# Self-attention in pairs of steps, with the transposes of both items ahead of both output products on TensorE

### What does this kernel compute?

```python
def _L0_attn_ref(hidden_states, q_w, kr_w, down_w, upk_w, upv_w, o_w):
    q = (hidden_states @ q_w.T).reshape(b, s, NH, HD).transpose(0, 2, 1, 3)
    k_r = hidden_states @ kr_w.T
    ...  # rotary positions on q and on the rotary part of k
    c_kv = hidden_states @ down_w.T
    k_c = c_kv @ upk_w.T
    v = (c_kv @ upv_w.T).reshape(b, s, NKV, HD).transpose(0, 2, 1, 3)
    ...
    scores = jnp.einsum('bhqd,bhkd->bhqk', q, kf) / jnp.sqrt(jnp.asarray(HD, dt))
    scores = jnp.where(causal, scores, jnp.finfo(dt).min)
    attn = jax.nn.softmax(scores, axis=-1)
    out = jnp.einsum('bhqk,bhkd->bhqd', attn, v)
    return out.transpose(0, 2, 1, 3).reshape(b, s, NH * HD) @ o_w.T

x = x + _L0_xattn_ref(_layernorm(x), ctx_512, ...)
x = x + _L0_attn_ref(_layernorm(x), ...)
x = x + _L0_ffn_ref(_layernorm(x), ...)
```

### What does the change do?

The self-attention's steps run in pairs: odd steps return at once, and an even step does the work of two items on each engine. Scores take a whole PSUM bank, and transposes and products with v get a buffer for each of the two items in banks 4 and 5. Mask, maximum, shift, exponential, sum, reciprocal and weighting are single instructions over 128 x 512 elements in place of two over 128 x 256. TensorE's order in a pair is: both projections, the transposes of both items (lag 4), both output products (lag 6), the scores of both items (lag 2), the products with v of both items (lag 4), and in two of four pairs the v projection. Since scores stand behind transposes, the sum, reciprocal and weighting of a pair are now taken up in the next pair's step by VectorE and GpSimd. The loop of tiles and the feed-forward's own code are unchanged. The diff, its kept and added lines for the engines (the removed ones stand in the kernel above):

```diff
@@ -200,9 +200,9 @@
         rk = carve(2, 2 * P)
         kz = carve(2, 2, 2, 2 * P)
         sm = carve(4, 2 * P)
-        smax = carve(2, 8)
-        ssum = carve(2, 8)
-        srcp = carve(2, 8)
+        smax = carve(16)
+        ssum = carve(16)
+        srcp = carve(16)
...
@@ -252,11 +252,14 @@
         def LNT(bank):
             return ps[:, bank, 256:512].rearrange("p (k t) -> p k t", k=KD)
-        SCS = ps[:, 2, 0:2 * P]
+        SCS = ps[:, 2, :]
         QS = [ps[:, 0:2, :].rearrange("p a b -> p (a b)")[:, 0:CH * FT], ps[:, 3, :]]
-        TRS = ps[:, 2, 2 * P:4 * P]
-        AVS = ps[:, 4:6, 0:2 * P]
-        AVP = AVS.rearrange("p h (k t) -> p h k t", k=4)
+        TRS = [ps[:, 4 + i, 0:2 * P] for i in range(2)]
+        AVS = [ps[:, 4:6, i * 2 * P:(i + 1) * 2 * P] for i in range(2)]
+        AVP = [x.rearrange("p h (k t) -> p h k t", k=4) for x in AVS]
+
+        def sm_pair(r):
+            return sm[:, r % 4:r % 4 + 2].rearrange("p i (g t) -> p (i g) t", g=8)
         def halves(c):
             return c.rearrange("p k (h t) -> p h k t", h=2)
@@ -707,39 +710,38 @@
...
@@ -707,39 +710,38 @@
                     nc.gpsimd.tensor_tensor(rq[:, w % 2, g].rearrange("p (t c s) -> p c t s", c=2, s=32), a1, a2,
                                             ALU.add).then_inc(srope_added, 1)
+                if alive(r, 4, cur, prev):
+                    pool.wait_ge(srcp_ready, n - 2)
+                    before = sm_pair(r + 2)
+                    nc.gpsimd.tensor_tensor(before, before, srcp.unsqueeze(2).to_broadcast([P, 16, 32]),
+                                            ALU.mult).then_inc(sweights_ready, 2)
+                if cur:
+                    if r == 0 and not prev:
+                        pool.wait_ge(op_done, NT)
+                    add(0)
+                    add(1)
                 if alive(r, 2, cur, prev):
+                    pool.wait_ge(smax_ready, n)
+                    scores = sm_pair(r)
+                    nc.gpsimd.tensor_tensor(scores, scores, smax.unsqueeze(2).to_broadcast([P, 16, 32]),
+                                            ALU.subtract).then_inc(sshifted, 2)
+                if r == 2 and cur and not is_tile(u, NF - 1):
                     split_lo(u + 1, 1 - par)
+                if cur and not prev and r in (2, 4):
                     if r == 2:
                         pool.wait_ge(ld_o, 16)
+                    for k in {2: (0,), 4: (1, 2, 3)}[r]:
                         four = slice(4 * k, 4 * k + 4)
                         nc.gpsimd.tensor_copy(WOH[0][:, four], WOS[:, four]).then_inc(wo_hi, 1)
+                if not cur and r == 0:
+                    pool.wait_ge(ld_d, 16)
+                    for k in range(2):
+                        rows = slice(4 * k, 4 * k + 4)
+                        nc.gpsimd.tensor_copy(WD[:, 0, rows], rD[:, rows]).then_inc(wd_hi, 1)
+                if is_tile(u, NF - 1):
                     pool.wait_ge(wf_hi, w + 1)
                     nc.gpsimd.tensor_tensor(GL[w // 2][:, w % 2], rF[w // 2][:, w % 2], GH[w], ALU.subtract).then_inc(wf_lo, 1)
...
@@ -906,61 +908,61 @@
...
@@ -906,61 +908,61 @@
             def s_step(u, r, cur, prev, par):
                 n = 8 * u + r
+                w = r // 2
+                if r % 2:
+                    return
+                def mask_keys(k):
+                    if k == 0:
+                        if r == 0 and not prev:
+                            act.wait_ge(bd_zero, 1)
+                        act.wait_ge(skeys_added, 4 * u + w + 1)
+                        at_least(act, sscore_done, n - 2)
                     keys = rk[:, w % 2].rearrange("p (a t) -> p a t", a=2)
+                    nc.scalar.mul(kz[:, w % 2, k, :, k * P:(k + 1) * P], keys, EVEN[:, k:k + 1])
+                    for half in range(2):
+                        mine = slice(64 * half + 32 * k, 64 * half + 32 * k + 32)
+                        other = slice(64 * half + 32 * (1 - k), 64 * half + 32 * (1 - k) + 32)
+                        last = nc.scalar.copy(kz[other, w % 2, k, :, (1 - k) * P:(2 - k) * P], keys[mine])
                     last.then_inc(keys_masked, 1)
+                if cur and not prev and r == 4:
+                    lnT_out(2 * NT, NT - 1, 7)
+                if alive(r, 4, cur, prev):
+                    act.wait_ge(strans_done, n - 2)
+                    at_least(act, sav_done, n - 4)
+                    for i in range(2):
                         for k in range(2):
+                            dst = bd[:, i].rearrange("p k (c b s) -> p k c b s", c=2, b=2)[:, :, :, k]
+                            last = nc.scalar.mul(dst, TRS[i].rearrange("p (k c s) -> p k c s", k=4, c=2), EVEN[:, k:k + 1])
                         last.then_inc(bd_act, 1)
+                if cur:
+                    mask_keys(0)
+                if alive(r, 4, cur, prev):
+                    act.wait_ge(sav_done, n - 2)
+                    at_least(act, sproj_done, n - 3)
+                    for i in range(2):
+                        nc.scalar.copy(halves(ctxH[:, i]), AVP[i]).then_inc(sctx_evac, 1)
+                if r in (0, 2) and cur:
+                    act.wait_ge(v_done, 2 * u + r // 2 + 1)
+                    if u > 1:
+                        act.wait_ge(sav_done, 8 * (u - 1))
+                    nc.scalar.copy(v[par][:, r // 2], VPS).then_inc(v_evac, 1)
                 if alive(r, 2, cur, prev):
+                    act.wait_ge(sshifted, n)
+                    nc.scalar.activation(sm_pair(r), sm_pair(r), ACT.Exp).then_inc(sexp_done, 2)
+                if cur:
+                    mask_keys(1)
+                if r == 0 and cur and not is_tile(u, NF - 1):
                     at_least(act, sqk_done, 8 * u)
                     split_hi(u + 1, 1 - par)
+                if is_tile(u, NF - 1):
                     if r == 0:
                         act.wait_ge(ld_f, 32)
...
@@ -1204,94 +1206,110 @@
...
@@ -1204,94 +1206,110 @@
             def s_step(u, r, cur, prev, par):
                 n = 8 * u + r
+                w = r // 2
+                if r % 2:
+                    return
+                def projection(g):
+                    for c in range(CH - g):
+                        cols = slice(c * P, (c + 1) * P)
+                        last = product(QS[g][:, c * FT:(c + 1) * FT],
+                                       [(WQ[0][:, kc, r + g, cols], WQ[1][:, kc, r + g, cols]) if c < 2
+                                        else (WKS[0][:, kc, w], WKS[1][:, kc, w]) for kc in range(KD)],
+                                       [(hU[par][:, 0, kc], hU[par][:, 1, kc]) for kc in range(KD)])
+                    last.then_inc(sqk_done, 1)
+                def turn():
+                    if alive(r, 4, cur, prev):
+                        pe.wait_ge(sweights_ready, n - 2)
+                        at_least(pe, sctx_lo, n - 4)
+                        for i in range(2):
+                            for e in range(2):
+                                last = nc.tensor.transpose(TRS[i][:, e * P:(e + 1) * P],
+                                                           sm[:, (r + 2 + i) % 4, e * P:(e + 1) * P], ident)
+                            last.then_inc(strans_done, 1)
                 if cur:
                     if r == 0:
                         pe.wait_ge(u_lo, u + 1)
                         if not prev:
                             pe.wait_ge(w_lo, 3)
+                    elif not prev:
                         pe.wait_ge(w_lo, w + 3)
                     at_least(pe, srope_mul, n - 1)
+                    projection(0)
+                    at_least(pe, srope_mul, n)
+                    if r == 0 and not prev:
                         pe.wait_ge(cx_evac, XP * NT)
                         pe.wait_ge(ae_ready, NT)
+                    if r in (2, 4):
+                        pe.wait_ge(v_evac, 2 * u + r // 2)
+                    projection(1)
+                if cur and not prev and r == 4:
+                    ln_transposes(2 * NT, 0, 7)
+                turn()
+                if alive(r, 6, cur, prev):
+                    wm, _ = item(r, 6)
+                    pe.wait_ge(sctx_lo, n - 4)
                     if wm == 0:
+                        pe.wait_ge(sresid_done, 2 * u + 1)
                         if not prev:
                             pe.wait_ge(lnT_evac, 2 * NT)
                     if not prev:
                         pe.wait_ge(wo_lo, wm + 1)
+                    for a in range(2):
+                        last = product(OPS[a], [(ctxH[:, a, pr], ctxL[a][:, pr]) for pr in range(4)],
+                                       [(WOH[0][:, 4 * wm + pr], WOH[1][:, 4 * wm + pr]) for pr in range(4)],
+                                       first=wm == 0, last=wm == 3)
+                        last.then_inc(sproj_done, 1)
+                if not cur and r == 0:
+                    pe.wait_ge(srope_mul, 8 * NF)
+                    for k in range(2):
```

(158 more changed lines are left out.)

164 lines of the change are left out of this document (9 added, 155 removed).

### Where does the old version spend its time?

One profiled execution on the slowest core, in us unless ns is written; L12 is line 12 of the kernel. 1 busy time (PEld: TensorE's weight loads), 2 busy tenths in 40 slices (PEclk: granted clock), 3 DMA queues, 4 the chain that ended last, 5 costly groups with the idle time before them and its releaser, 6 DMA issues. The chain is left out here.

```text
span 1076.6 us, 26841 instructions
## 1 busy us (share of the span) xinstructions
PE 1008.7 (94%) x9513; PEld 861.0 (80%) x9513; DVE 854.0 (79%) x2176; ACT 593.3 (55%) x1605; POOL 598.9 (56%) x857
## 2 busy tenths in 40 slices
PE   5998999999999999999667899999999998999998
PEld 4776777877777778777446788988888987899998
DVE  6777788888888888888766888888888898667673
ACT  3436666766666667766553466566565666322221
POOL 1237677767676677767634755555465557222221
PEclk9999999999999999999989999999999999999999
DMA  9412122121112122121413000000000000000000
GB/s 345 143 52 82 48 60 63 46 62 49 61 48 63 49 63 60 48 63 48 140 47 158 1 2 2 2 1 2 2 2 2 2 2 2 2 12 20 10 19 20
DMA packets 28512, 51.19 MB, mean 48 GB/s; under 512 B 3432, under 2 KB 17384, under 8 KB 26728
## 3 DMA queue, kind: packets, MB, share of 16 engines
q1 hardware_dynamic: 28392, 49.61, 14.7%
HBM read 46.45 MB, written 3.15 MB: 46 GB/s over the span
## 5 line engine op out<-in xcount | busy, mean ns | idle before, releaser
L999 PE MATMUL ps<-rounded 128*128 128x256 f32 x1376 | 405.8, 295 | 4.4 <-ACT words L958 3.0
L1001 PE MATMUL ps<-rounded 128*128 128x256 f32 x1376 | 390.8, 284 | 0.0
L1000 PE MATMUL ps<-rounded 128*128 128x256 f32 x1376 | 390.3, 284 | 0.0
L999 PEld LDWEIGHTS ps<-rounded 128*128 128x128 f32 x1376 | 259.7, 189 | 19.6 <-issue 16.2
L1000 PEld LDWEIGHTS ps<-rounded 128*128 128x128 f32 x1376 | 260.3, 189 | 1.4
L1001 PEld LDWEIGHTS ps<-rounded 128*128 128x128 f32 x1376 | 260.0, 189 | 1.4
L623 POOL TENSOR_TENSOR words<-words 128x256 f32<-128x256 f32 (+1 forms) x128 | 128.3, 1003 | 155.5 <-DVE words L1491 154.3
L808 ACT ACTIVATE words<-words 128x256 f32<-128x256 f32 x256 | 116.0, 506 | 41.8 <-DVE words L1453 41.0
L795 ACT ACTIVATE words<-ps,words 128x257 f32<-128x257 f32 x256 | 119.6, 476 | 18.8 <-DVE words L1447 13.2
L1487 DVE TENSOR_TENSOR words<-ps,words 128x256 f32<-128x256 f32 x192 | 80.5, 419 | 33.0 <-PE ps L1001 31.1
L1447 DVE TENSOR_REDUCE words<-ps 128x2 f32<-128x514 f32 x128 | 82.0, 681 | 27.5 <-PE ps L1078 27.5
(11 more groups left out here) (124 smaller groups left out, 1901.9 us busy)
## 6 DMA issues: line engine op xcount, KB each, us to landing
words<-in_kvT SPq DMA_DIRECT2D x64, 257.0 KB, 2.6
words<-in_pairs SPq DMA_DIRECT2D x8, 1024.0 KB, 7.1
words<-in_kvn SPq DMA_DIRECT2D x64, 128.0 KB, 2.4
words<-in_x SPq DMA_DIRECT2D x2, 1024.0 KB, 10.4
words<-in_qS SPq DMA_DIRECT2D x1, 2048.0 KB, 7.9
words<-in_gu SPq DMA_DIRECT2D x2, 1024.0 KB, 9.0
words<-in_oS SPq DMA_DIRECT2D x1, 2048.0 KB, 7.8
out<-words SPq DMA_DIRECT2D x8, 256.0 KB, 2.1
```

Of the source, the lines that this page charges most:

```text
L999: nc.tensor.matmul(o, wh, xh, start=first and j == 0, stop=False)
L1000: nc.tensor.matmul(o, wh, xl, start=False, stop=False)
L1001: ins = nc.tensor.matmul(o, wl, xh, start=False, stop=last and j == n - 1)
```

### How long did it take before?

| what | value |
|---|---|
| time, median of 3 runs | 1083.15 us (1080.33 to 1084.32) |
| profiled execution, its own time | 1078.38 us |
| its span in the trace | 1076.6 us |
| PE busy in the span | 1008.7 us (94%) |
| DVE busy | 854.0 us (79%) |
| ACT busy | 593.3 us (55%) |
| POOL busy | 598.9 us (56%) |
| scores of the self-attention (L1248), first and last start | 581.9 and 920.2 us |

### What happened to the run time?

Change in run time: +4.6%.

The changed kernel takes 1131.74 us (median of 4 runs, 1130.08 to 1135.11) against 1082.43 us before: a ratio of 1.046 with a 95% interval of 1.0428 to 1.0492, 49.3 us slower. The profiled execution has a span of 1129.0 us.

A forecast was written before the change was run, and what follows sets the result against it. TensorE sets the pace before; pairing makes a softmax loop of about 11.0 us a pair against 10.5, hiding saved switches. 1083 us plus 18 (15 from 31 pairs, 3 from filling and draining) gives 1101 us, range 1087 to 1116.

The forecast's parts named there:

- a steady loop: Self-attention's steady pairs: transposes wait for the previous pair's weighting; loop 10.9 to 11.1 us, 31 pairs +15 us.
- filling and draining: Self-attention's ends: filling and draining by whole pairs, with the softmax chain bare at the end, put at +3 us.
- a bare chain at the end: End of the self-attention: softmax chain with nothing covering it, included in the +3 us for filling and draining.
- a pair's growth: Steady self-attention: a pair goes from 10.5 to about 11.0 us.
- POOL's shift and weighting over 512 elements: Loop term on POOL: shift and weighting together 2.4 to 2.6 us; nearer 1.0 us each would favour the faster side.
- The 32 scores: Loop term on TensorE: twice 0.69 us less overlap, 1.3 us, and a switch of 0.2 us.
- The output products with the switch behind them: Loop term on TensorE: 24 matmuls at a start every 0.12 us, 2.9 us, and a switch 0.2 us.
- the eight hand-overs: Loop term: eight hand-overs of 0.05 to 0.1 us each, 0.5 us.
- saved switches: TensorE's fewer switches between kinds of matmul: at most 0.4 us a pair, about 12 us in 31 pairs, none showing.

### Why was the prediction wrong?

**The direction was right, the size was not.** The forecast was 1101 us with a range of 1087 to 1116, from 15 us of a steady loop and 3 us of filling and draining. Measured were 1131.7 us, 49 us slower. Each of the two terms missed, and in opposite directions. That the sign came out right is mostly luck: the loop that was to give 15 us gave 2.5 in the steady tiles, and nearly all of the loss came from the term put at 3 us.

**Main cause.** The loss lies at the ends of the self-attention (46.5 of the 52.4 us by which the trace is longer), and its largest part that a run isolated is extra work in the softmax loop of the last tile. Paired steps let each pair's transposes wait for the pair before it, through scores, mask, maximum, shift, exponential, sum, reciprocal and weighting. In the last tile ScalarE's cast and POOL's subtraction for the feed-forward's weights stand between shift and weighting, and pairs there take 14.5 to 15.5 us against 10.45 to 10.85 us. With only those subtractions moved behind the next weighting the kernel took 1114.6 us, 17.2 us less, and the intervals were 10.45 to 11.1 us. At the start of the stage the first v projection stood on TensorE ahead of the cross-attention's last output product, and waited 3.7 us for the rotations; with it moved behind that product, along with two edits that act only later, the 5th pair's transposes came 6.3 us earlier. A larger part by the traces, 21.7 us, lies in the drain, which no run isolated. The Trainium skill, PSUM — Partial Sum Buffer, section Engine vs sequencer instructions, says that the queues of ScalarE, VectorE and GpSimd are strict FIFO; this trace agrees: the reciprocal ended at 945.75 us, and the weighting behind the subtraction started at 948.94 us.

**The failed step: filling and draining put at 3 us.** The forecast spoke of whole pairs and a bare chain at the end, but priced neither the rows of the last tile nor the low-rate matmuls behind a wait. In the traces the start of the stage adds 9.0 us (0.6 of it from ahead of the stage), the last tile 15.8 us and the drain 21.7 us. The source has the cast and the subtraction in the step's order, and the added lines had them behind the shift and ahead of the next step's weighting: this could be read beforehand. In the kernel before they stood in the same queues, but there an item was weighted in the step before the one that transposed it.

**The loop was seen, and mis-sized.** It was put at 10.9 to 11.1 us and a pair's growth at 0.5 us. The pairs take 10.45 and 10.85 us, so 10.64 us on average over 21 pairs against 10.52 us before, 2.5 us in all. One loop took 10.45 us where 10.9 were added up. POOL's shift and weighting over 512 elements took 1.05 us each, 2.1 us together, where 2.4 to 2.6 us were added up. The 32 scores took 1.1 and not 1.3 us, and no switch of 0.2 us showed behind them. The output products with the switch behind them took 3.0 us, from 741.73 to 744.72 us, near the 2.9 and 0.2 us forecast. Against that the eight hand-overs came to 0.85 and not 0.5 us.

**That saved switches would not show was right in the steady part.** Idle time before the score loads fell from 7.5 us in 45 steps to 2.9 us in 23 pairs, and 19.0 us of waits for the weighting took its place.

**The clock was left out.** Behind a wait of 3.8 us the transposes took 1.11 in place of 0.66 us for four, and matmuls started every 0.21 in place of 0.12 us. These are the levels of 1.2 and 2.4 GHz. Behind a wait of 3.5 us the transposes still took 0.66 us, and the starts went to every 0.21 us some 1.0 us after they began. With identity transposes issued in the waits, the granted clock of 900 to 985 us rose from 0.80 to 0.94, and the kernel took 1126.4 us, 5.3 us less. So the clock is a second cost that the waits bring with them, and at least about a tenth of the loss. The Trainium skill, TensorE: Matmul & The Clock Gate, Part 1, calls the throttled state the default that activity releases. The run with the added transposes agrees: the clock rose with them from 0.80 to 0.94.

**What the order inside the pair does.** The change puts transposes ahead of output products. With output products ahead of transposes the kernel took 1114.7 us in its one run, 17 us less, yet the steady tile stayed at 42.9 against 42.6 us. With output products between scores and products with v it took 1130.3 us, no gain: the scores then ended 2.8 us earlier in the loop, but the mask waited 1.9 us behind the rotations on VectorE, and the exponential 0.7 us behind copies of the products with v on ScalarE. My theory that the output products in the loop cost time in the steady tiles fell with these two runs: a wait taken away in one place came back in another.

**What stays open.** With the last tile's subtractions, the drain's order and the first v projection all moved, the kernel still took 1105.5 us, 24.7 us over before, and its trace is 19.6 us longer than that of before in the stretch from the 31st pair's transposes to the end. In the changed kernel the last pair's transposes start 15.1 us behind its first scores (956.24 and 971.36 us), and in the one before 8.0 us behind the last item's (919.69 and 927.68 us). Part of that chain is a detour: the exponential ended at 960.88 us and the sum started at 968.29, since VectorE's order has the feed-forward's first elementwise product ahead of it. With the feed-forward's first step moved behind the last pair the chain took 9.9 us (958.89 to 968.76 us), but the kernel 1128.6 us, 3 us less, which the intervals do not tell from nothing. The reason is in the same traces. From the 31st pair's transposes to the feed-forward's first activation pass 5.6 us before, 15.0 in the changed kernel and 24.5 with that step moved; from there to the end 151.6, 164.0 and 151.8 us. So the feed-forward either starts into the drain and is held up by it, or waits until the drain is over, while before the change it started early and took no longer for it. That whole pairs leave TensorE too little other work to cover this is argued from these rows. It was not isolated: the drain in single steps was not tried. Nor was the rest of the first tile's filling isolated, some 2 us of lag; there the cast of the output weights stands in POOL's order in the same way.

### What carries over to other kernels?

When steps are merged, write down the loop from one step's result to the next step's use of it, in each engine's own order, and add to it everything that stands between in those queues, in the first and the last tile by themselves: once-only work that single steps covered can lengthen every merged step that it stands in, here by some 4 us each. That the engines' work fits over a steady tile says nothing of the ends, and a wait of TensorE there costs again in the rate of the matmuls behind it. Moving one consumer out of such a loop helps only if no other queue ties it back in.

### What did the runs show of the hardware?

The multiplication and the subtraction on POOL with one broadcast operand took 0.62 us for 128 x 256 and 1.05 us for 128 x 512 elements, so merging two of them saved 0.19 us, while the addition of two full 128 x 512 operands (L710) took 1.28 us: the row with the same count of elements was no measure for the other. That the broadcast operand makes the difference is not shown, as the subtraction of two full 128 x 1024 operands (L747) took 2.00 us at 946.99 us, which is less than twice 1.05. Such a POOL instruction can also be much slower beside VectorE. In the drain of the changed kernel the weighting took 1.82 us where it takes 1.05 elsewhere, while VectorE subtracted 128 x 1024 elements:

```profile
969.24 1.16 DVE L1673 TENSOR_TENSOR rounded<-words,rounded 128x1024 fp32r<-128x1024 f32 x1
...
969.48 1.82 POOL L717 TENSOR_TENSOR words<-words 128x512 f32<-128x512 f32 x1 [3.05 <-DVE words L1639]
```

Two shifts of the first tile took 1.89 us beside such subtractions of VectorE (at 609.29 and 625.33 us). That the two compete was not tried by itself.
